# Probabilities and head outputs laid out by bank, the gating ahead of the mass, and GpSimd's power behind the sum of the rotated keys

### What does this kernel compute?

```python
def attn_layer(x, Wqkv, qs, ksc, Wo):
    q, k, v = heads(x @ Wqkv)
    q = l2norm(q) * qs
    k = l2norm(k) * ksc
    q = q * cos * scale + rotate_half(q) * sin * scale
    k = k * cos / scale + rotate_half(k) * sin / scale
    sim = einsum(q, k of this window and the one before) * 8, masked to a band
    return (softmax(sim) @ v) @ Wo

def ffn_layer(x, g, bln, W1, b1, W2, b2):
    a, gate = split((layernorm(x) * g + bln) @ W1 + b1)
    return a * gelu(gate) @ W2 + b2

for i in range(6):
    x = attn_layer(shift_tokens(x), ...) + x
    x = ffn_layer(shift_tokens(x), ...) + x
```

### What was edited?

The probabilities and the head outputs get the bank as their outer index. A bank of the probabilities holds the heads of one parity; a bank of the head outputs holds every second pair of heads. The values' projection, the loop over the value products and the slices of the output weights follow that order. TensorE waits for each bank on its own before it transposes it. VectorE gates before it sums the mass. GpSimd takes the power after the sum of the rotated keys.

```diff
@@ -827,11 +827,11 @@
         v_win = [sb(f"v_win{i}", [128, BLOCKS, PAIRS * HEAD]) for i in range(2)]
         row_max = sb("row_max", [128, HEADS])
         logits = sb("logits", [128, 2, PAIRS, 2 * WINDOW])
-        probs = sb("probs", [128, PAIRS, 2, 2 * WINDOW])
+        probs = sb("probs", [128, 2, PAIRS, 2 * WINDOW])
         mass = sb("mass", [128, HEADS])
         inv_mass = sb("inv_mass", [128, HEADS])
         p_t = sb("p_t", [128, PAIRS, TILE])
-        heads_out = sb("heads_out", [128, PAIRS, 2, HEAD])
+        heads_out = sb("heads_out", [128, 2, PAIRS // 2, 2, HEAD])
         o_t = sb("o_t", [128, PAIRS, TILE])
         shift_f = sb("shift_f", [128, TWO])
         dev = sb("dev", [128, 2, DIM])
@@ -1006,12 +1006,12 @@
                                            ALU.mult).then_inc(alonged[0], 1)
                         add_turned(0, p)
                         cross(1, p, mine)
+                    if live["p"]:
+                        add_turned(1, p)
                     if live["norm"]:
                         pool.wait_ge(var_kept, h + 2)
                         after(pool, scaled_f, 2 * (h + 1))
                         pool.tensor_tensor(rstd_f[:, :], var_f[:, :], minus_half[:, 0:2], ALU.pow).then_inc(rstd_made, 1)
-                    if live["p"]:
-                        add_turned(1, p)
 
                 run(pool, step)
 
@@ -1032,7 +1032,7 @@
                         act.wait_ge(centred, 2 * a + par + 1)
                         after(act, p_turned, 2 * a)
                         after(act, massed, a)
-                        act.activation(probs[:, :, par, :], logits[:, par, :, :], ACT.Exp).then_inc(weighed, 1)
+                        act.activation(probs[:, par, :, :], logits[:, par, :, :], ACT.Exp).then_inc(weighed, 1)
 
                     if live["down"]:
                         act.wait_ge(down_in, (layer_of(s - 5) + 1) * 32)
@@ -1140,13 +1140,14 @@
                         after(dve, rooted, p)
                         dve.tensor_reduce(sums[:, j, :], squares[j][:, :, :], AX.X, ALU.add).then_inc(summed[j], 1)
 
-                    def divide_out(par):
-                        dve.wait_ge(mixed, 2 * b + par + 1)
+                    def divide_out(t):
+                        dve.wait_ge(mixed, 2 * b + t + 1)
                         dve.wait_ge(mass_inverted, b + 1)
                         after(dve, o_turned, 2 * b)
-                        dve.tensor_tensor(heads_out[:, :, par, :], bank_s[:, par, :].rearrange("p (a e) -> p a e", e=HEAD),
-                                          inv_mass[:, :].rearrange("p (a b) -> p a b", b=2)[:, :, par].unsqueeze(2)
-                                          .broadcast_to([128, PAIRS, HEAD]), ALU.mult).then_inc(scaled_out, 1)
+                        dve.tensor_tensor(heads_out[:, t, :, :, :],
+                                          bank_s[:, t, :].rearrange("p (g b e) -> p g b e", b=2, e=HEAD),
+                                          inv_mass[:, :].rearrange("p (b g t) -> p t g b", b=2, t=2)[:, t].unsqueeze(3)
+                                          .broadcast_to([128, PAIRS // 2, 2, HEAD]), ALU.mult).then_inc(scaled_out, 1)
 
                     def centre_scores(par):
                         heads = slice(PAIRS * par, PAIRS * par + PAIRS)
@@ -1167,14 +1168,6 @@
                                           inv_norm[:, j, :].unsqueeze(2).broadcast_to([128, HEADS, HEAD]),
                                           ALU.mult).then_inc(united[j], 1)
 
-                    if live["b"]:
-                        dve.wait_ge(weighed, 2 * b + 2)
-                        after(dve, mass_inverted, b)
-                        dve.tensor_reduce(mass[:, :], probs[:, :, :, :].rearrange("p a b c -> p (a b) c"), AX.X,
-                                          ALU.add).then_inc(massed, 1)
-                        dve.wait_ge(massed, b + 1)
-                        after(dve, scaled_out, 2 * b)
-                        dve.reciprocal(inv_mass[:, :], mass[:, :]).then_inc(mass_inverted, 1)
                     if live["down"]:
                         for i, (_, size) in enumerate(CHUNKS):
                             dve.wait_ge(gelued, NC_ * h + i + 1)
@@ -1182,6 +1175,14 @@
                             dve.scalar_tensor_tensor(hidden[0:size, i, :], up_out(i)[0:size, 0:TWO],
                                                      w_ffn[0:size, F_B1A + i:F_B1A + i + 1], gelu[0:size, i, :],
                                                      ALU.add, ALU.mult).then_inc(gated, 1)
+                    if live["b"]:
+                        dve.wait_ge(weighed, 2 * b + 2)
+                        after(dve, mass_inverted, b)
+                        dve.tensor_reduce(mass[:, :], probs[:, :, :, :].rearrange("p b a c -> p (b a) c"), AX.X,
+                                          ALU.add).then_inc(massed, 1)
+                        dve.wait_ge(massed, b + 1)
+                        after(dve, scaled_out, 2 * b)
+                        dve.reciprocal(inv_mass[:, :], mass[:, :]).then_inc(mass_inverted, 1)
                     if live["p"]:
                         sum_squares(0)
                         sum_squares(1)
@@ -1232,9 +1233,9 @@
                     mm.then_inc(signal, 1)
 
                 rotated_flat = [r[:, :, :].rearrange("p h e -> p (h e)") for r in rotated]
-                probs_flat = probs[:, :, :, :].rearrange("p a b c -> p (a b c)")
-                heads_flat = heads_out[:, :, :, :].rearrange("p a b e -> p (a b e)")
-                values = w_qkv[:, 2 * INNER:].rearrange("i (a b e) -> i b a e", a=PAIRS, b=2)
+                probs_flat = probs[:, :, :, :].rearrange("p b a c -> p (b a c)")
+                heads_flat = heads_out[:, :, :, :, :].rearrange("p t g b e -> p (t g b e)")
+                values = w_qkv[:, 2 * INNER:].rearrange("i (g t x) -> i t g x", t=2, x=2 * HEAD)
 
                 def step(s, h, odd, live):
                     p, a, b, mine = s + 1, s, s - 1, 1 - odd
@@ -1257,10 +1258,11 @@
                                            start=True, stop=True)
                         mm.then_inc(q_projected, 1)
                     if live["b"]:
-                        pe.wait_ge(weighed, 2 * b + 2)
+                        pe.wait_ge(weighed, 2 * b + 1)
                         after(pe, xb_ready, b)
                         stand_alone(pe, passed)
                         for j in range(2):
+                            pe.wait_ge(weighed, 2 * b + j + 1)
                             transposes(bank_s[:, j, :], probs_flat, j, p_turned)
                     if live["p"]:
                         pe.wait_ge(k_in, (layer_of(p) + 1) * 16)
@@ -1289,14 +1291,16 @@
                         pe.wait_ge(p_laid, 2 * b + 2)
                         pe.wait_ge(v_spread, 256 * b + 256)
                         stand_alone(pe, passed)
-                        for a_ in range(PAIRS):
+                        for i in range(PAIRS):
+                            par, g = i // 4, i % 4
                             for w in range(BLOCKS):
-                                for par in range(2):
-                                    rows = slice(HEAD * par, HEAD * par + HEAD)
-                                    mm = pe.matmul(bank_s[WINDOW * w:WINDOW * w + WINDOW, par, HEAD * a_:HEAD * a_ + HEAD],
-                                                   p_t[rows, a_, WINDOW * w:WINDOW * w + WINDOW],
-                                                   v_win[mine][rows, w, HEAD * a_:HEAD * a_ + HEAD], start=True, stop=True)
-                                    if (a_, w) == (PAIRS - 1, BLOCKS - 1):
+                                for t in range(2):
+                                    rows = slice(HEAD * t, HEAD * t + HEAD)
+                                    part = slice(HEAD * (2 * g + par), HEAD * (2 * g + par) + HEAD)
+                                    mm = pe.matmul(bank_s[WINDOW * w:WINDOW * w + WINDOW, t, part],
+                                                   p_t[rows, i, WINDOW * w:WINDOW * w + WINDOW],
+                                                   v_win[mine][rows, w, part], start=True, stop=True)
+                                    if (i, w) == (PAIRS - 1, BLOCKS - 1):
                                         mm.then_inc(mixed, 1)
                     if live["a"]:
                         pe.wait_ge(rotated_in[1], a + 1)
@@ -1304,8 +1308,8 @@
                             pe.wait_ge(q_laid, 2 * a + j + 1)
                             transposes(bank_t[:, j, :], rotated_flat[1], j, k_turned)
                     if live["b"]:
-                        pe.wait_ge(scaled_out, 2 * b + 2)
                         for j in range(2):
+                            pe.wait_ge(scaled_out, 2 * b + j + 1)
                             transposes(bank_s[:, j, :], heads_flat, j, o_turned)
                     if live["a"]:
                         band = (band_bf[:, mask_other, :] if odd else band_now[:, :]).unsqueeze(1)\
@@ -1337,9 +1341,9 @@
```

(8 more changed lines are left out.)

### What did one profiled run look like?

How to read it: one execution, slowest core, us unless ns; L and a number is a source line. 1 busy time by engine, 2 the same in 40 slices (tenths; PEclk the granted TensorE clock), 3 DMA queues, 4 the chain that set the end, 5 groups by cost and what they waited for, 6 DMA issues and landing times. The chain is left out here.

```text
span 1951.7 us, 85518 instructions
## 1 busy us (share of the span) xinstructions
PE 1756.5 (90%) x34760; PEld 1283.6 (66%) x34760; DVE 1443.4 (74%) x1962; ACT 1393.3 (71%) x2301; POOL 1458.5 (75%) x967
## 2 busy tenths in 40 slices
PE   7774699899999999999999999999999999999994
PEld 3453366676766777777766677677767776767773
DVE  4765587777787777777778777777787777777774
ACT  2321477788778787787877878878778787787872
POOL 3221587788788888888888878888888888888871
PEclk9975799999999999999999999999999999999997
DMA  4000122223222223332223222223222232322220
GB/s 155 2 2 1 37 69 57 61 63 90 65 73 65 58 58 88 75 75 55 58 60 97 67 67 60 65 61 99 63 68 65 56 90 69 76 61 55 56 65 22
DMA packets 93580, 123.42 MB, mean 63 GB/s; under 512 B 27760, under 2 KB 41808, under 8 KB 93392
## 3 DMA queue, kind: packets, MB, share of 16 engines
q1 hardware_dynamic: 93232, 122.42, 24.8%
q10 hardware_dynamic: 288, 0.13, 0.0%
HBM read 20.74 MB, written 1.05 MB: 11 GB/s over the span
## 5 line engine op out<-in xcount | busy, mean ns | idle before, releaser
L971 POOL TENSOR_TENSOR across<-unit,turns 128x1024 f32<-128x1024 f32 x192 | 538.2, 2803 | 213.4 <-issue 204.3
L978 POOL TENSOR_TENSOR rotated<-along,across 128x1024 f32<-128x1024 f32 x192 | 452.6, 2357 | 16.0 <-DVE along L1217 2.0
L1141 DVE TENSOR_REDUCE sums<-squares 128x16 f32<-128x1024 f32 x192 | 232.2, 1214 | 152.8 <-ACT squares L1028 152.8
L1004 POOL TENSOR_TENSOR along<-unit,turns 128x1024 f32<-128x1024 f32 x96 | 227.3, 2367 | 0.0
L1230 PEld LDWEIGHTS turn<-identity,rotated 128*128 128x128 f32 x1536 | 172.1, 141 | 80.4 <-issue 68.9
L1230 PE MATMUL turn<-identity,rotated 128*128 128x128 f32 x1536 | 204.8, 276 | 17.9 <-POOL rotated L978 14.9
L1277 PE MATMUL proj_b<-w_qkv,shift_a 128*128 128x512 f32 x384 | 183.8, 601 | 30.3 <-DVE hidden L1182 30.3
L1217 DVE TENSOR_TENSOR along<-unit,turns 128x1024 f32<-128x1024 f32 x96 | 208.2, 2168 | 0.0
L1341 PE MATMUL proj_a<-w_qkv,shift_a 128*128 128x512 f32 x384 | 191.3, 621 | 6.0 <-issue 4.8
L1256 PE MATMUL proj_a<-w_qkv,shift_a 128*128 128x512 f32 x384 | 184.4, 603 | 6.2 <-POOL shift_a L961 3.5
L1370 PE MATMUL att<-o_t,w_o 128*128 128x128 f32 x1536 | 188.7, 276 | 0.0
(11 more groups left out here) (199 smaller groups left out, 3428.6 us busy)
## 6 DMA issues: line engine op xcount, KB each, us to landing
v_win<-val SPq DMA_DIRECT2D x1536, 64.0 KB
w_qkv<-wqkv_dram SPq DMA_DIRECT2D x18, 512.0 KB, 3.9
w_o<-wo_dram SPq DMA_DIRECT2D x6, 512.0 KB, 4.7
where<-positions_dram SPq DMA_DIRECT2D x1, 2048.0 KB, 11.5
w_ffn<-ffn_dram SPq DMA_DIRECT2D x12, 170.5 KB, 2.3
w_ffn<-ffn_dram SPq DMA_DIRECT2D x6, 192.0 KB, 2.3
x_tok<-x_dram SPq DMA_DIRECT2D x4, 256.0 KB, 4.3
out_dram<-final SPq DMA_DIRECT2D x4, 256.0 KB, 2.4
```

The costliest lines, as they stand in the source:

```text
L971: pool.tensor_tensor(a[:, :, ::-1, :], u, table, ALU.mult).then_inc(acrossed[j], 1)
L978: pool.tensor_tensor(rotated[j][:, :, :], along[j][:, :, :], across[j][:, :, :], ALU.add).then_inc(rotated_in[j], 1)
L1004: pool.tensor_tensor(along[0][:, :, :], unit[0][:, :, :], turns[mine][:, 0, :].unsqueeze(1).broadcast_to([128, HEADS, HEAD]), ALU.mult).th ...
L1141: dve.tensor_reduce(sums[:, j, :], squares[j][:, :, :], AX.X, ALU.add).then_inc(summed[j], 1)
```

### How fast was the old version?

| what | value |
|---|---|
| median of 3 runs | 1952.95 us (1948.63 to 1954.26) |
| the profiled execution's own time | 1953.46 us |
| its span in the profile | 1951.7 us |
| TensorE busy | 1756.5 us, 90% |
| GpSimd busy | 1458.5 us, 75% |
| VectorE busy | 1443.4 us, 74% |
| ScalarE busy | 1393.3 us, 71% |
| TensorE busy from 1000 to 1750 us | 712.61 of 750 us, at a granted clock of 1.00 |

### Did it help?

The edit saved 4.7% of the run time.

The changed kernel takes 1858.88 us (median of 4 runs, 1858.84 to 1860.81) against 1950.79 us for the kernel before beside it: a ratio of 0.953, 95% interval 0.9511 to 0.9549.

The account below looks back on a forecast made before the run. TensorE was taken to bound the kernel in the layers; gating 30, division 24 and power 10 us sum to 64 us, from 1953 to about 1889 us, with a range of 1868 to 1922 us.

Parts of the forecast that it names:

- the three waits: TensorE's idle before the key projection (gating, 30.3 us), head-output transposes (division, 34.0 us) and rotated-key transposes (GpSimd, 14.9 us).
- The layouts by themselves cost nothing: The new layouts of probabilities and head outputs leave sizes and counts alike, so they were counted as zero.
- The waits' idle rows, 79 us together, are all that can be gained: TensorE's idle time before three groups over the whole run, 79 us together, was taken as the most the change could gain.
- The gating's wait goes entirely, for 30 us: Before the key projection, once per pair of steps: gating ends about 1.4 us sooner, ahead of the mass; 30 us gained.
- Awaiting each half of the division by itself for 24 us: Before the head-output transposes, every step: the first four start after the first half division; 34 less 10 is 24 us.
- the power behind the sum for 10 us: GpSimd's power moves behind the rotated keys' sum, winning about 0.5 us; 10 of the 14.9 us wait counted as gained.
- both shifts are about 0.5 us: At the rotated keys, the sum gains only about 0.5 us and TensorE arrives earlier by about as much.
- Some 0.1 us of the division's wait stays per step: Before the head-output transposes: four transposes take about 0.55 us, a half division 0.69 us, so some 0.1 us stays.
- The even step that the prediction read: The timeline step used for the division and GpSimd waits, with the power at 1.69 us and VectorE's product until 1031.68.
- up to 0.79 us: TensorE's wait for both halves of the division before the head-output transposes, said to fall in every step.
- The way to slower, VectorE's product at 3.43 us in every step: VectorE and GpSimd hold one another up: 3.43 us against mean 2.17, costing 121 us, about 2010 us; slower given 0.04.

### Why the prediction had the right waits and too small a gain

The main cause of the outcome: TensorE, which takes the layers' work in program order, no longer waits for the gating (once per pair of steps) nor for the division by the mass (once per step), and waits less long for GpSimd's sum of the rotated keys. From 300 to 1750 us its busy share rose from 94.8 to 99.1 per cent, and a pair of steps went from 35.08 to 33.05 us, which over 48 pairs is 97 us; the run gave 91.9 us, from 1950.8 to 1858.9. Of the 2.03 us per pair 0.93 lie at the key projection, which had waited for the gating, 0.20 in the value products of the odd step, 0.45 at the division in the odd step, and 0.44 in the even step for the division and GpSimd's sum together.

- **TensorE bounds the layers, and the three waits are what the change acts on: right.** Undoing one part alone gave 58.8 us back with the mass ahead of the gating, 42.8 us with both halves of the division awaited together, and 19.2 us with the power ahead of the sum; each time the wait that belongs to the part headed TensorE's waits between 300 and 1750 us (45.4, 45.7 and 25.4 us of idle time). The three add up to more than the 91.9 us, so they are not shares of it: a wait put back last is longer than it was beside the others.
- **The layouts by themselves cost nothing: right.** With the layouts alone the kernel took 1951.32 us against 1950.84 for the kernel before beside it.
- **The waits' idle rows, 79 us together, are all that can be gained: wrong, and this is the step that failed.** The kernel gained 92 us and still keeps 10.5 us of the rows' waits. In an odd step of the trace before, the idle time in front of the key projection was 0.70 us, but putting the gating first brought its start 0.86 us nearer to the start of the transposes ahead of it, and the projection's own start 0.07 us nearer to its successor's: 0.93 us (medians of some 40 pairs). An idle row begins to count only at the end written down for the last matmul, and a group that doesn't wait starts before that end: the eight transposes are written as 1.04 us long, and the next group starts after 0.87. The changed kernel still has a wait that its idle rows understate: in the even step the transposes of the rotated keys start 0.13 us after GpSimd's sum has ended, and 1.75 us after the value products; where both halves of the division are awaited together, and TensorE comes later, it is 1.52 us. So 0.23 us of this wait are left per pair, of 0.37 (1.89 us) before. The Trainium skill, page "Perfetto Trace Analysis", section "Tensor Engine Instruction (MATMUL, LD_WEIGHTS)", says that the end of a TensorE instruction in the profile is not observed but estimated, from its size and the SBUF delay. The traces here agree in part: "busy" TensorE time fell by 25.1 us for the same matmuls, while the groups' own busy times add up to only 7.0 us less, so 18 us of it are overlap of the written ends. The 7.3 us of the value products (160.8 to 153.5 us) are real, since there the starts of the single products lie closer together.
- **The gating's wait goes entirely, for 30 us: it went, and the term was mis-sized.** With the gating moved alone (and the layouts) the kernel took 1905.2 against 1951.9 us, 46.7 us. Per pair it is 0.93 us at the projection and 0.20 us in the odd step's value products, which went from 1.69 to 1.50 us; 1.12 us times 48 would be 54 us, and by the mean pair between 300 and 1700 us (35.21 against 34.18) it is 49.
- **Awaiting each half of the division by itself for 24 us, the power behind the sum for 10 us: mis-sized, as each depends on the others.** With the split waits alone (and the layouts) the kernel gained 22.8 us, since in the even step GpSimd's sum became the next thing awaited (its idle time grew from 0.28 us in a usual step to 0.67 us) and took back all that the division gave. Added to the gating the split gave 27.1 us (1905.2 to 1878.1). The power added to gating and split gave 19.2 us; added to the gating with the division awaited as a whole it gave nothing that can be told from zero: 1905.2 to 1901.6 us, with ranges that overlap, and pairs of 33.96 and 33.95 us. (Of these two kernels the second also awaits the probabilities by halves, before which TensorE idled under 1 us in either.) So the power's place matters only once TensorE no longer waits for the division behind it. The prediction saw that TensorE would arrive earlier and that both shifts are about 0.5 us, yet it counted part of the wait as it stood in the rows before, not the wait that the split would have made. That the power's move starts the sum about 0.5 us earlier was right in size, but not for the reason given. It was read from a step where the sum needed VectorE's long product. In the usual step it is GpSimd's own product that ends last: the sum follows it after 0.63 us with the power between and after 0.13 us without. In the order gating, split, power the terms are 46.7, 27.1 and 19.2 us: 93 us, where 30, 24 and 10 were forecast.
- **Some 0.1 us of the division's wait stays per step: about right in the odd step, not in the even one.** In the odd step the split transposes are 1.18 us apart from their successor, 0.16 more than unsplit. In the even step of the changed kernel hardly anything stays (1.01 us, against 0.97 where the power is put back and TensorE comes later).
- **The even step that the prediction read was not the usual one.** In it VectorE's product took 3.43 us and GpSimd's 2.35. Of 40 even steps between 300 and 1700 us of the run before, 32 had a product of VectorE of 1.21 to 1.22 us, with GpSimd's at some 3.4, and 8 one of 3.2 to 3.4 us. The terms used the totals of the waits, so this didn't move them, but "up to 0.79 us" was a rare wait: the transposes of the rotated keys stood 1.89 us ahead of those of the head outputs there, and 1.22 us in the median.
- **The way to slower, VectorE's product at 3.43 us in every step: it didn't come.** The mean went from 2.17 to 2.30 us. The usual product of the even step grew from 1.22 to 1.58 us and that of the odd step from 2.68 to 3.11, with the long even ones gone. GpSimd's mean product stayed at 2.8 us, but this hides that the two engines do hold one another up, before as after: in the usual even step GpSimd's product takes 3.3 to 3.4 us against 2.35 undisturbed, and it stands in the chain to the sum that TensorE awaits there. The change neither made this nor removed it.

What stays open: why the distance from the odd step's value products to the next group is 1.70 us where both the mass and the power come first, 1.50 us wherever the gating comes first, and 1.54 us with the mass first and the power behind the sum. Up to the 49th of the 128 products the starts are the same (0.48 us after the first); then the kernel before is 0.11 us behind the changed one at the 65th product, 0.03 us at the 97th and 0.18 us at the 113th, at the same granted clock of 1.00. The new order of the products is not the reason, since with the layouts alone it stayed at 1.69. It is 0.2 us per pair, 7 to 10 us of the 92.

### What carries over to other kernels?

Size a wait of TensorE by the distance between the starts of two groups, with and without the wait (another step of the same kernel often shows the group without it), and not by the idle time of a row: here 0.93 us against 0.70. Where several waits stand in one stretch of an in-order engine, ask what would be awaited next once the first is gone: the power's move was worth nothing that could be measured while the division was awaited as a whole, and 19 us once its halves were awaited singly. Look at many repeats of a step before one of them is taken as typical: here 8 of 40 differed from the rest.

### What did the runs show of the hardware?

In these traces VectorE's product of two SBUF operands and GpSimd's products don't run side by side. In a rare even step of the kernel before, both started at 1028.25; GpSimd's took its usual 2.35 us and VectorE's 3.43 us, 1.08 us past GpSimd's end. In the changed kernel VectorE's was issued at 1019.53, while GpSimd's sum ran to 1020.03, and ended 1.08 us after that, and GpSimd's next product took 3.33 us in place of 2.35. The Trainium skill, page "SBUF — State Buffer", section "SBUF: two separate sides", calls the port that the two engines share an exclusive lock that an instruction holds to its end; these durations agree. Which of the two comes first changed with a shift of some tenths of a microsecond: VectorE's product of the even step was 1.22 us in 30 of 41 steps with only the gating moved, and 1.58 us in the median with only the waits split.
